# A selective-scan layer in chunks of 128 tokens: another order of SyncE's queue, a loop body of four chunks, a sequence's tail run inside the next one, and A*dt issued ahead of the sums

### Which function is being tuned?

```python
def step(h, inp):
    u_t, dt_t, B_t, C_t = inp
    dA = jnp.exp(dt_t[:, :, None] * A)
    h = dA * h + (dt_t * u_t)[:, :, None] * B_t[:, None, :]
    y_t = jnp.einsum('bds,bs->bd', h, C_t)
    return (h, y_t)
```

### What does the change do?

- SyncE: the eight stores of B's parts (`bp_d`) move from step 16 to step 13, ahead of the stores of dt (step 15), and the reload of dt's first half moves from step 16 to step 17, where it stands behind the load of `u_diag`'s last quarter. For that, ScalarE rounds B's second part at step 11 instead of 12, and GpSimd makes B's rests at steps 10 and 12 instead of 11 and 14.
- The hardware loop has seven bodies of four chunks in a sequence instead of 14 of two. The first pair of sequences stands ahead of the outer loop.
- The tail of a sequence's last chunk runs in the steps of the next sequence's first chunk; only that of the very last chunk is run out at the end.
- TensorE: in each step `arg` stands ahead of `add_states` instead of behind it (and, at step 23, ahead of `turn_y`).

```diff
+UNROLL = 4
...
-            def chunk(c, r, q, order, first=False, before_last=False, last=False):
+            def chunk(c, r, q, order, first=False, before_last=False, last=False, bare=False):
                 for k in range(STEPS):
-                    step(c, r, k, first, last)
-                    if not first:
+                    step(c, r, k, first, last, bare)
+                    if first and not bare:
+                        tail(c - 1, 1 - r, NQ - 1, k, order - 1 if many else None, drained=False)
+                    elif not bare:
                         tail(c - 1, 1 - r, q - 1, k, order, drained=False)
...
-                if last:
-                    for k in range(STEPS):
-                        tail(c, r, q, k, order, drained=True)
+            def sequence(c0, order, bare=False):
+                chunk(c0, 0, 0, order, first=True, bare=bare)
+                chunk(c0 + 1, 1, 1, order)
+                with eng.Fori(0, (NQ - 4) // UNROLL) as j:
+                    for i in range(0, UNROLL, 2):
+                        c = eng.snap(j * UNROLL + (c0 + 2 + i))
+                        q = eng.snap(j * UNROLL + (2 + i)) if many else None
+                        chunk(c, 0, q if many else 0, order)
+                        chunk(c + 1, 1, q + 1 if many else 0, order)
+                chunk(c0 + (NQ - 2), 0, NQ - 2, order, before_last=True)
+                chunk(c0 + (NQ - 1), 1, NQ - 1, order, last=True)
...
             def front(c, r, k, opens):
+                if k == 13:
+                    sp.wait_ge(b_rests.sem, b_rests.all(c))
+                    for pair, (_, part) in enumerate(PAIRS):
+                        sp.dma_start(bp_d[r, pair].rearrange("t n s -> n t s"),
+                                     b_part[:, part, :]).then_inc(b_stored.sem, 16)
                 if k == 15:
                     sp.wait_ge(dt_rests.sem, dt_rests.all(c))
...
-                if k == 16:
-                    sp.wait_ge(b_rests.sem, b_rests.all(c))
-                    for pair, (_, part) in enumerate(PAIRS):
-                        sp.dma_start(bp_d[r, pair].rearrange("t n s -> n t s"),
-                                     b_part[:, part, :]).then_inc(b_stored.sem, 16)
+                if k == 17:
                     read = now(sp, arg_ready.at(c - 1, VU - 1))
                     sp.wait_ge(dt_stored.sem, dt_stored.all(c))
                     sp.wait_ge(arg_ready.sem, read)
                     load_dt(r, 0)
...
                 outer(c, r, k)
                 add_carry(c, k)
+                arg(c, k + AHEAD)
                 if k >= 5:
                     add_states(c, k)
                 if k == 23:
                     pe.wait_ge(xpre_ready.sem, xpre_ready.all(c + 2))
                     turn_y(c, 0)
-                arg(c, k + AHEAD)
```

More of the change, by code:

```diff
@@ L247, in run @@
         def run(eng, seq_start, early, front, prime, step, tail, orders=(None,)):
-            def chunk(c, r, q, order, first=False, before_last=False, last=False):
+            many = len(orders) > 1
+            def chunk(c, r, q, order, first=False, before_last=False, last=False, bare=False):
                 for k in range(STEPS):
-                    step(c, r, k, first, last)
-                    if not first:
+                    step(c, r, k, first, last, bare)
+                    if first and not bare:
+                        tail(c - 1, 1 - r, NQ - 1, k, order - 1 if many else None, drained=False)
+                    elif not bare:
                         tail(c - 1, 1 - r, q - 1, k, order, drained=False)
-                    front(c + 1, 1 - r, k, opens=first)
+                    front(c + 1, 1 - r, k, opens=bare)
                     if before_last or last:
-                        early(c + 2, int(last), k, order + 1 if len(orders) > 1 else None, begins=before_last)
+                        early(c + 2, int(last), k, order + 1 if many else None, begins=before_last)
                     else:
                         early(c + 2, q + 2, k, order, begins=False)
-                if last:
-                    for k in range(STEPS):
-                        tail(c, r, q, k, order, drained=True)
+            def sequence(c0, order, bare=False):
[9 more added lines that the diff above has]
+                chunk(c0 + (NQ - 1), 1, NQ - 1, order, last=True)
             for k in range(STEPS):
@@ L269, in run @@
             prime()
-            with eng.Fori(0, NSEQ // len(orders)) as turn:
+            for order in range(len(orders)):
+                sequence(order * NQ, order, bare=order == 0)
+            with eng.Fori(1, NSEQ // len(orders)) as turn:
+                seq_start(turn)
                 for order in range(len(orders)):
[L272 to L282, removed]
+                    sequence(eng.snap((turn * len(orders) + order) * NQ), order)
+            for k in range(STEPS):
+                tail(NSEQ * NQ - 1, 1, NQ - 1, k, 3, drained=True)
         block = ctx.enter_context(nc.Block())
@@ L331, in _ @@
             sp.sem_inc(weights_loaded, 16)
-            images = {"this": 0}
+            images = {"this": 0, "next": 1 % NB, "last": 0, "end": NB - 1}
             def token_rows(image, order, q, i):
                 view = image.rearrange("b i j c -> (b i) j c")
-                b, at = images["next" if order == 2 else "this"], q * RT + i
-                if order == 1:
+                b, at = images[{2: "next", -1: "last", 3: "end"}.get(order, "this")], q * RT + i
+                if order % 2 == 1:
                     return view[bass.ds(b * N1 + at, 1), :, :].rearrange("a b c -> (a b) c")
@@ L345, in seq_start @@
                 images["next"] = sp.snap((turn + 1) % NB)
+                images["last"] = sp.snap(turn - 1)
             def load_u(r, half):
@@ L404, in front, with step @@
                     load_dt(r, 1)
-            def step(c, r, k, first, last):
+            def step(c, r, k, first, last, bare):
                 if k in (1, 9, 17):
@@ L416, in tail @@
                         sp.dma_start(res[i * N1:(i + 1) * N1, :],
-                                     token_rows((x, mid)[order], order, q, i)).then_inc(res_loaded.sem, 16)
+                                     token_rows((x, mid)[order % 2], order, q, i)).then_inc(res_loaded.sem, 16)
                 if k == 31:
@@ L421, in tail @@
                     for i in range(RT):
-                        sp.dma_start(token_rows((mid, out)[order], order, q, i),
+                        sp.dma_start(token_rows((mid, out)[order % 2], order, q, i),
                                      o_sb[i * N1:(i + 1) * N1, :]).then_inc(o_stored.sem, 16)
@@ L669, in prime, with step @@
                     exps(0, k)
-            def step(c, r, k, first, last):
-                if k == 4 and first:
+            def step(c, r, k, first, last, bare):
+                if k == 4 and bare:
                     set_w(c, r, 0)
@@ L678, in step @@
                     copy_yT(c, 0)
-                if k != 4 or first:
+                if k != 4 or bare:
                     exps(c, k + AHEAD)
@@ L751, in front @@
                     nc.scalar.activation(b_part[:, 0, :], b_sb[:, :], ACT.Copy).then_inc(b_rounded.sem, 1)
+                if k == 11:
+                    act.wait_ge(b_rests.sem, b_rests.at(c, 0))
+                    nc.scalar.activation(b_part[:, 1, :], b_sb[:, :], ACT.Copy).then_inc(b_rounded.sem, 1)
                 if k == 12:
@@ L755, in front @@
                     nc.scalar.activation(dt_part[:, 0, :, :], dt_sb[:, :, :], ACT.Copy).then_inc(dt_rounded.sem, 1)
-                    act.wait_ge(b_rests.sem, b_rests.at(c, 0))
-                    nc.scalar.activation(b_part[:, 1, :], b_sb[:, :], ACT.Copy).then_inc(b_rounded.sem, 1)
                 if k == 14:
@@ L972, in front @@
                 if k == 10:
+                    pool.wait_ge(b_rounded.sem, b_rounded.at(c, 0))
+                    nc.gpsimd.tensor_tensor(b_sb[:, :], b_sb[:, :], b_part[:, 0, :], ALU.subtract).then_inc(b_rests.sem, 1)
                     pool.wait_ge(plus.sem, plus.at(c, 4))
@@ L977, in front @@
                 if k == 11:
-                    pool.wait_ge(b_rounded.sem, b_rounded.at(c, 0))
-                    nc.gpsimd.tensor_tensor(b_sb[:, :], b_sb[:, :], b_part[:, 0, :], ALU.subtract).then_inc(b_rests.sem, 1)
                     pool.wait_ge(dt_ready.sem, dt_ready.all(c))
@@ L985, in front @@
                                             ALU.subtract).then_inc(dt_rests.sem, 1)
-                if k == 14:
+                if k == 12:
                     pool.wait_ge(b_rounded.sem, b_rounded.all(c))
```

### What does the profiler show before the change?

One profiled execution on the slowest core, in us unless ns is written; L12 is line 12 of the kernel. 1 busy time (PEld: TensorE's weight loads), 2 busy tenths in 40 slices (PEclk: granted clock), 3 DMA queues, 4 the chain that ended last, 5 costly groups with the idle time before them and its releaser, 6 DMA issues.

```text
span 23113.0 us, 1356098 instructions
## 1 busy us (share of the span) xinstructions
PE 18051.9 (78%) x594632; PEld 15870.0 (69%) x594632; DVE 20053.5 (87%) x9234; ACT 14078.0 (61%) x26423; POOL 12046.2 (52%) x21038
## 2 busy tenths in 40 slices
PE   6777777777777777777777777777777777777777
PEld 5667666666666666666666676666666666666666
DVE  7888888888888888888888888888888888888888
ACT  5656666666666666666666666566666666666665
POOL 4555555555555555555555555555554555555555
PEclk8988888888888998898989889898988988988898
DMA  2222222222222222222222222222222222222222
GB/s 74 73 79 73 79 73 76 76 73 80 72 78 74 77 75 74 78 72 78 74 78 75 76 76 75 78 72 78 74 78 74 73 80 73 79 73 77 75 74 77
DMA packets 3602649, 1745.35 MB, mean 76 GB/s; under 512 B 1855058, under 2 KB 3530322, under 8 KB 3596387
## 3 DMA queue, kind: packets, MB, share of 16 engines
q1 hardware_dynamic: 3596386, 1653.43, 25.9%
HBM read 944.59 MB, written 707.79 MB: 71 GB/s over the span
## 4 chain that ended last, share of the span: by engine, by line
PE 33%; SPq 17%; issue 16%; DVE 14%; POOL 8%; DMA 6%; ACT 5%; DVEq 0%; POOLq 0%; ACTq 0%
DVE h L828 14%; PE in_ps L456 10%; PE y_ps L497 10%; DMA u_diag<-up_d 6%; SPq L352 5%; SPq L379 5%; PE arg_ps L483 5%; SPq L358 3%; PE fr_ps L527 3%; SPq L374 3%; PE in_ps L469 2%; PE fr_ps L569 1%; ACT decay L640 1%; POOL dt_part L992 1%; PE fr_ps L563 1%
## 5 line engine op out<-in xcount | busy, mean ns | idle before, releaser
L828 DVE TENSOR_TENSOR_SCAN h<-decay,in_ps 128x1024 f32<-128x1024 f32 x8192 | 19793.7, 2497 | 2862.8 <-PE in_ps L469 2797.6
L640 ACT ACTIVATE decay<-arg_ps 128x1008 f32<-128x1008 f32 x8198 | 8757.1, 1068 | 8782.8 <-PE arg_ps L483 8695.5
L456 PE MATMUL in_ps<-u_diag,b_lhs 128*128 128x64 bf16 x131072 | 5655.1, 199 | 4344.0 <-DMA u_diag<-up_d 1967.7
L456 PEld LDWEIGHTS in_ps<-u_diag,b_lhs 128*128 128x128 bf16 x131072 | 4835.4, 102 | 5209.8 <-DVE h L828 2195.1
L497 PE MATMUL y_ps<-h,w_y 128*32 128x64 f32 x262144 | 5649.3, 238 | 29.3 <-DVE h L828 21.2
L497 PEld LDWEIGHTS y_ps<-h,w_y 128*32 128x32 f32 x262144 | 4558.3, 118 | 226.3 <-DVE h L828 22.2
L483 PE MATMUL arg_ps<-dt_rhs,a_diag 32*128 32x64 bf16 x131168 | 3525.9, 195 | 391.4 <-ACT first_a L641 341.7
L483 PEld LDWEIGHTS arg_ps<-dt_rhs,a_diag 32*128 32x128 bf16 x131168 | 2514.7, 96 | 1144.8 <-ACT first_a L641 503.4
L951 POOL TENSOR_TENSOR conv<-conv,lnv 128x512 f32<-128x512 f32 x774 | 1038.3, 1341 | 2853.7 <-ACT conv L705 2714.2
L469 PE MATMUL in_ps<-first_b,ident_b 128*128 128x8 bf16 x49152 | 2483.3, 171 | 0.6 <-POOL first_b L892 0.6
L881 POOL TENSOR_TENSOR first<-first_a,carry 128x64 f32<-128x64 f32 x2016 | 819.1, 406 | 3058.7 <-ACT first_a L641 2881.1
(11 more groups left out here) (99 smaller groups left out, 16417.1 us busy)
## 6 DMA issues: line engine op xcount, KB each, us to landing
up_d<-u_part SPq DMA_DIRECT2D x2056, 256.0 KB, 3.4
u_diag<-up_d SPq DMA_DIRECT2D x8200, 64.0 KB, 3.2
dt_rhs<-dt_d SPq DMA_DIRECT2D x4112, 64.0 KB
dt_d<-dt_part SPq DMA_DIRECT2D x1542, 64.0 KB, 2.2
b_lhs<-bp_d SPq DMA_DIRECT2D x514, 128.0 KB, 5.0
xt<-in_x SPq DMA_DIRECT2D x516, 64.0 KB
bp_d<-b_part SPq DMA_DIRECT2D x2056, 16.0 KB
res<-in_x SPq DMA_DIRECT2D x256, 64.0 KB, 2.4
```

The source lines that it names most:

```text
L456: nc.tensor.matmul(in_ps[:, k % 2, b, :, n * TB:(n + 1) * TB].rearrange("p j (t z) -> p t j z", z=2), b_lhs[:, r, (k // VU) * TB + n, :], ...
L640: nc.scalar.activation(decay[:, k % NDEC, :, :, 1:TS], arg_ps[:, :, :, 1:TS], ACT.Exp)
L828: nc.vector.tensor_tensor_scan(h[:, g % 2, :, :, u].rearrange("p a t -> p (a t)"), decay[:, k % NDEC, :, :, :].rearrange("p b j t -> p (b ...
```

### How long did it take before?

| what | value |
|---|---|
| median of 3 runs | 23001.28 us (22990.02 to 23011.97) |
| profiled execution, its own time | 23114.85 us |
| profiled execution, span | 23113.0 us |
| granted TensorE clock, mean | 0.895 |
| DVE busy | 20053.5 us (87%) |
| PE busy | 18051.9 us (78%) |
| ACT busy | 14078.0 us (61%) |
| POOL busy | 12046.2 us (52%) |
| scans, line 828 | 8192, 19793.7 us busy; 2862.8 us of idle time before them, 2797.6 us of it ended by PE |

### What did the forecast say?

VectorE bounds the kernel, so only its idle time, about 11 us of a chunk's 90, can be won. Savings of 1920, 280 and 105 us, taken as 2300, less 400 given back: 23001 to 21100 us, range 20700 to 21700.

### What happened to the run time?

The kernel now needs 7.2% less time.

| kernel | median | runs |
|---|---|---|
| before | 23003.9 us | 22990.02 to 23011.97 |
| after | 21337.5 us | 21327.75 to 21348.56 |

The ratio is 0.9276, with a 95% interval of 0.926 to 0.9292: 1666 us off. The profiled execution spans 21343.3 us at a mean granted clock of 0.935, before 23113.0 us at 0.895.

A forecast was written before the change was run, and what follows sets the result against it.

The forecast's parts named there:

- the main cause: Step 24: VectorE stands 5.2 to 7 us while TensorE awaits u_diag's last quarter; the wait should go, about 6.3 us a chunk.
- the new limit: Next step 0: dt*u is still stored, reloaded and needed, with less time around it; 400 us given back, 1.5 a chunk.
- the queue's new order with what it gives back: SyncE's queue: ending step 24's wait and most of its ripple wins 7.5 x 256 = 1920 us; 400 us given back.
- the loop's turns: At each loop turn VectorE loses about 5 us beyond an ordinary chunk boundary; 56 of 112 turns go: 280 us.
- the sequences' ends: A sequence's run-out costs VectorE about 15 us; seven go: 105 us.
- The sum of 11 us: SyncE's queue: B's stores and dt's reload hold up u_diag's last-quarter load for 11.0 us; it starts some 11 us earlier.
- A\*dt ahead of the sums: TensorE's steps: gives ScalarE an earlier start, worth little where VectorE is saturated; no size given.
- The feared way to the other side: A*dt waits for ScalarE's decay, holding up sums: 0.3 us in 32 x 256 steps, 2460 us back, time 23160 us.
- the ripple behind the old pause: After step 24's wait, TensorE's first matmuls ran at the low granted clock; most of the ripple goes, 1.2 us.

### Why was the prediction right, and where its terms were off?

The forecast was 21100 us, in a range of 20700 to 21700, and 21337.5 us was measured. It put the bound (VectorE), the main cause and the new limit in the right places, and was 237 us too low, on a gain of 1900 that it expected. By terms: the queue's new order with what it gives back was 90 us too high, the loop's turns 230 us too high, the sequences' ends some 75 us too low.

**The main cause.** The forecast said that the last quarter of `u_diag` (TensorE's operand, loaded by quarters of a chunk) waited for no data, only behind B's stores and dt's reload in SyncE's queue, and that the new order would end the wait at step 24. Shown: with nothing but that order, and the earlier rounding of B that it needs, put into the kernel before, the time fell to 0.9377 of it, 6.2 of the 7.2 per cent that the whole change brought. VectorE's idle time at step 24 went from 1660 us to 0, and at steps 25 to 31 from 338 to 144.

**Its size was about right.** The term was 1920 us, less 400 us given back, 1520 in all; alone the new order gave 6.2 per cent, 1433 us of 23004. The idle time that went at steps 24 to 31 was 1660 + 194 = 1854 us; 300 us came back at steps 0 to 3, and the scans are 64 us longer in all (19793.7 to 19858.0), a term that the forecast did not have.

**The new limit at step 0.** The forecast gave back 400 us for dt\*u, which is stored, reloaded and needed at step 0. That the limit is there is shown: with dt\*u stored ahead of B's reload, 4 to 5 us earlier, the changed kernel went from 0.9276 to 0.9095 of the time before, and TensorE's wait for `u_diag` from 436 to 54 us. The 400 us were near the 300 us that came back and the 416 us that this move won.

**Both halves of the new order are needed.** The forecast added the 6.5 us of B's stores and the 4.3 us of dt's reload as if either shortened the wait. With B's stores early alone the kernel took 0.9593 of the time before; with the reload put behind alone only 0.9937, because A\*dt needs that reload at step 26 and TensorE then waited 950 us for it, and another 358 us of VectorE's idle time came up at steps 0 to 3. The sum of 11 us described when the load starts, and not what is won: a move to the back of a queue costs what waits for the moved entry.

**The loop's turns were mis-sized most.** The body of four chunks saves 56 returns to the loop's start, which at 5 us were to give 280 us. With the body of two chunks put back alone, the changed kernel took 0.9298 of the time before against 0.9276: some 50 us, uncertain by about as much, and far from 280. The 5 us fitted the kernel before (4.8 us of idle time a turn), where nothing else was late at a chunk's start; with the wait for `u_diag` at the same place a turn added 2.0 us of idle time. The step of the forecast that failed is to add a saving at a chunk's start to a give-back at the same chunk's start, as if the two did not overlap.

**A\*dt ahead of the sums** was called worth little; with A\*dt behind the sums again the changed kernel took 0.9276 of the time before, as it did with it ahead, so its worth is nothing that can be measured. The feared way to the other side, A\*dt that waits for ScalarE and holds up the next products, did not come: TensorE's wait for `first_a` there is 342.1 us after and 341.7 us before. The 23160 us that the forecast named for it leave out its own 400 us; by its terms they are 21100 + 2460 = 23560 us.

**The sequences' ends**, where the last chunk's tail no longer runs out by itself, were put at 105 us. In the traces the first chunk of a sequence had on average 17.5 us of idle time at steps 0 to 12 before and 4.5 after, 104 us in eight. No run changed this alone. By subtraction (0.9377 - 0.9276, less the 0.0022 of the turns and nothing for A\*dt) some 180 us are left for it, so about 75 us are not assigned; the ratios' intervals are of that size.

### What carries over to other kernels?

In an in-order queue of transfers, look for a load that waits for no data and sits behind entries that do or that are slow to issue; move what is ahead of it to where the queue idles, and check for each entry moved back which step needs it. When one such wait goes, the next link of the same queue is the next limit: look at the issue time of every entry between data that are ready and the load that brings them back. Savings at one place in time don't add to a give-back at the same place.

### What did the runs show of the hardware?

**Eight transfers cost more to issue than one takes to land.** The eight loads of a quarter of `u_diag` held SyncE's queue for 6.04 us after the change (9346.29), 0.75 us each, while the page before has 3.2 us from issue to landing of one. The Trainium skill says, on "DMA: Bandwidth & Descriptors", section "Issuing engines are not separate DMA queues", that the time to initiate a DMA is usually small relative to the DMA itself. For one transfer these traces roughly agree (0.75 against 3.2 us), for a row of eight they don't, and it is the row that counted: the order of issue alone moved the time by 6.2 per cent.

**VectorE's scans and ScalarE's exponentials are slower beside TensorE's sums over states.** The same scan took 2.28 us on average where fewer than 10 matmuls of the sums started during it, and 2.62 us with 35 or more (before and after alike: 1863 and 4881 scans before, 1748 and 5593 after). An exponential of 128 x 1008 elements took 1.01 us with none started during it (6075 of 8198 before, 2499 after) and 1.27 us with 25 or more (5432 after). For the exponentials a run changed this alone: their mean rose from 1068 to 1186 ns when A\*dt went ahead of the sums, and it is 1065 ns with A\*dt behind them in the same kernel. For the scans it is only seen side by side. What the engines share there was not tried; the Trainium skill, on "SBUF — State Buffer", section "Who interferes with whom", has only the port pair shared by VectorE and GpSimd as a source of contention, which doesn't cover a matmul slowing a scan or an exponential.

**Behind the pause at step 24 TensorE ran at the low clock.** The windows of the trace before around that pause (stretch and its length in us, TensorE busy, its granted clock as a share of 2.4 GHz, DMA share, GB/s):

```profile
10139.00:10142.00 3.00, 0.78 (x19) 1.00 0.38 100
10142.00:10146.00 4.00, 0.00 (x0) 0.50 0.60 117
10146.00:10149.00 3.00, 2.99 (x70) 0.50 1.09 375
10149.00:10152.00 3.00, 3.00 (x70) 0.50 0.92 318
10152.00:10155.00 3.00, 3.00 (x89) 0.96 0.06 19
```

TensorE did nothing from 10142 to 10146 us; the granted clock fell to 0.50, that is 1.2 GHz, and stayed there for the next 6 us of work. VectorE's next pauses, 1.54 us at 10153.31 and 0.43 us at 10156.08, stand right behind that stretch: the ripple behind the old pause. That the clock alone makes them was not tried apart from the pause. The same is seen, smaller, at a chunk's start after the change, where TensorE waited for `u_diag` (windows of the trace after):

```profile
9368.00:9380.00 12.00, 10.12 (x395) 1.00 0.47 151
9380.00:9388.00 8.00, 5.79 (x170) 0.76 0.22 70
9388.00:9392.00 4.00, 4.00 (x104) 0.62 0.40 121
```

VectorE's 2.00 us of idle time at 9389.88 stand in that stretch. The mean granted clock rose from 0.895 to 0.935 with the change, and to 0.948 where the wait at a chunk's start went as well.
